# Attention steps of half a quad, with swapped head groups, a separate bank for transposed maxima, and the first attention's row mask added by VectorE

## What was changed

The two score banks and the two banks of the attentions' values (`ps_x`) become two score banks, one bank `ps_v` for the values and projections of both attentions, and one bank `ps_r` for the transposed maxima. The loops run over steps, two for each position. The maxima of the step before are transposed behind each round and added on half the partitions, and each half of a quad waits for its own addition only. The order of head groups alternates with the position. The key scores' mask is multiplied ahead of the wait for the addition, and the row scores' mask of A is added by VectorE in the instruction that takes the maximum. Normalising an attention's values moves behind VectorE's addition and side job. Many side jobs move by one to three steps and to other banks (three such moves are shown). The core of the diff:

```diff
-        ps_x = {k: psum(f"ps_x_{k}") for k in (A, C)}
+        ps_v = psum("ps_v")
+        ps_r = psum("ps_r")
+        def group(quad, half):
+            return (PLACE[quad] - 1 + half) % 2
...
+        def previous_half(step):
+            pos, half = divmod(step - 1, 2)
+            return quad_of(pos + 1), half
...
         def pe_wait_maximum(pe, q, half):
-            n = number(q)
+            wait(pe, max_taken, half_number(q, half))
...
-        def pe_maximum_scores(q, half, j, qt):
+
+        def pe_maximum_scores(q, j, qt):
             r = slice(32 * j, 32 * j + 32)
             return nc.tensor.matmul(row_scores[:, j % 2, qt * SEQ:(qt + 1) * SEQ], queries(q)[r, qt * P:(qt + 1) * P],
-                                    keys(q)[r, :], start=(qt == 0), stop=(q.kind == C and qt == QT - 1))
+                                    keys(q)[r, :], start=(qt == 0), stop=(qt == QT - 1))
...
-                pe.wait_ge(max_added, n + 1)
...
+        def pe_mask(bank, q):
+            nc.tensor.matmul(bank, ident_b[:, :], mask_bf[:, q.b % 2, 1, :], start=True, stop=False)
 
         def pe_round(pe, now, then, half):
             if then is not None:
                 pe_wait_maximum(pe, then, half)
             if now is not None:
                 pe_wait_scores(pe, now, half)
-            of_then, of_now = (0, 2) if half == 0 else (2, 0)
+                if now.kind == A:
+                    for n in range(2):
+                        pe_mask(key_scores[:, n, :], now)
+                pe.wait_ge(max_added, half_number(now, half) + 1)
             for t in range(QT):
                 if then is not None:
-                    for j in (of_then, of_then + 1):
-                        ins_then = pe_maximum_scores(then, half, j, t)
+                    for j in heads_of(group(then, half)):
+                        ins_then = pe_maximum_scores(then, j, t)
                 if now is not None:
-                    for j in (of_now, of_now + 1):
-                        ins_now = pe_scores(now, half, j, t)
-            if then is not None and then.kind == A:
-                for n in range(2):
-                    ins_then = nc.tensor.matmul(row_scores[:, n, :], ident_b[:, :], mask_bf[:, then.b % 2, 0, :],
-                                                start=False, stop=True)
-            if now is not None and now.kind == A:
-                for n in range(2):
-                    ins_now = nc.tensor.matmul(key_scores[:, n, :], ident_b[:, :], mask_bf[:, now.b % 2, 1, :],
-                                               start=False, stop=True)
+                    for j in heads_of(group(now, half)):
+                        ins_now = pe_scores(now, j, t)
             if then is not None:
                 ins_then.then_inc(max_scores, 1)
             if now is not None:
                 ins_now.then_inc(scores_ready, 1)
 
-        def pe_maximum_rows(pe, q):
-            pe.wait_ge(max_taken, 2 * number(q) + 2)
+        def pe_maximum_rows(pe, q, half):
+            n = half_number(q, half)
+            pe.wait_ge(max_taken, n + 1)
+            wait(pe, max_added, n)
             for qt in range(QT):
-                ins = nc.tensor.matmul(row_scores[:, 0, qt * P:(qt + 1) * P], row_max[q.kind][q.par][:, qt, :], ident[:, :],
+                ins = nc.tensor.matmul(ps_r[:, qt * P:(qt + 1) * P], row_max[q.par][MAX_TILE[q, half]][:, qt, :], ident[:, :],
                                        start=True, stop=True, is_transpose=True)
             ins.then_inc(max_rows, 1)
...
-            bank, v = ps_x[q.kind], v_op[q.kind]
-            pos = values_place(q.kind, q.b, q.c)
+            bank, v = ps_v, v_op[q.kind]
+            step = values_step(q.kind, q.b, q.c)
             pe.wait_ge(exp_done, 2 * last + 2)
-            wait(pe, norm_done, normalised_by(q.kind, pos - 1))
+            wait(pe, norm_done, chunk_number(q.kind, q.b, q.c))
             if q.kind == A:
...
         def pe_layers(pe):
-            for pos in range(FIRST, LAST):
-                i, k = divmod(pos, 8)
+            for step in range(2 * FIRST, 2 * LAST):
+                pos, half = divmod(step, 2)
                 now, then, past = quad_of(pos), quad_of(pos + 1), quad_of(pos - 1)
+                maximised, of_half = previous_half(step)
                 if now is not None or then is not None:
-                    pe_round(pe, now, then, 0)
-                if past is not None and past.par == 1:
+                    pe_round(pe, now, then, half)
+                if maximised is not None:
+                    pe_maximum_rows(pe, maximised, of_half)
+                if half == 1 and past is not None and past.par == 1:
                     pe_values(pe, past)
-                pe_side(pe, i, 2 * k)
-                if now is not None or then is not None:
-                    pe_round(pe, now, then, 1)
-                pe_side(pe, i, 2 * k + 1)
-                if then is not None:
-                    pe_maximum_rows(pe, then)
+                pe_side(pe, *divmod(step, 16))
...
-            of = row_max[q.kind][q.par][:, :, :].rearrange("p t (j r) -> p j t r", j=4)[:, 2 * half:2 * half + 2, :, first]
-            if q.kind == A:
-                nc.vector.tensor_reduce(of, row_scores[:, :, :].rearrange("p j (t k) -> p j t k", t=QT), AX_X, ALU.max
-                                        ).then_inc(max_taken, 1)
-                return
-            m = C_NUMBER[q]
-            ve.wait_ge(ld[f"bias_q{m % 2}"], 16 * (m // 2 + 1))
+            g = group(q, half)
+            of = row_max[q.par][MAX_TILE[q, half]][:, :, :].rearrange("p t (j r) -> p j t r", j=4)[:, 2 * g:2 * g + 2, :, first]
+            if q.kind == C:
+                m = C_NUMBER[q]
+                ve.wait_ge(ld[f"bias_q{m % 2}"], 16 * (m // 2 + 1))
+            else:
+                ve.wait_ge(S["mask_ready"], q.b + 1)
             for j in range(2):
                 for qt in range(QT):
+                    added = (bias_q[:, C_NUMBER[q] % 2, 2 * g + j, qt, :] if q.kind == C
+                             else mask_bf[:, q.b % 2, 0, qt * SEQ:(qt + 1) * SEQ])
                     ins = nc.vector.tensor_tensor_reduce(
-                        row_scores[:, j, qt * SEQ:(qt + 1) * SEQ], row_scores[:, j, qt * SEQ:(qt + 1) * SEQ], bias_q[:, m % 2, 2 * half + j, qt, :],
+                        row_scores[:, j, qt * SEQ:(qt + 1) * SEQ], row_scores[:, j, qt * SEQ:(qt + 1) * SEQ], added,
                         1.0, -3.0e38, ALU.add, ALU.max, of[:, j, qt:qt + 1])
             ins.then_inc(max_taken, 1)
 
-        def ve_add_maximum(ve, q):
-            ve.wait_ge(max_rows, number(q) + 1)
-            nc.vector.tensor_tensor(queries(q), row_scores[:, 0, 0:SEQ], queries(q), ALU.add).then_inc(max_added, 1)
-
-        def heads_of(half):
-            return slice(2 - 2 * half, 4 - 2 * half)
...
+            g = group(q, half)
+            r = slice(64 * g, 64 * g + 64)
+            ve.wait_ge(max_rows, half_number(q, half) + 1)
+            nc.vector.tensor_tensor(queries(q)[r, :], ps_r[r, 0:SEQ], queries(q)[r, :], ALU.add).then_inc(max_added, 1)
...
         def ve_normalise(ve, q):
             n = chunk_number(q.kind, q.b, q.c)
             ve.wait_ge(pv_done, n + 1)
-            nc.vector.reciprocal(sum_inv[:, :], ps_x[q.kind][:, SEQ:2 * SEQ]).then_inc(inv_ready, 1)
-            ve.wait_ge(inv_ready, n + 1)
             if q.c == 0:
                 wait(ve, S["wa_out"] if q.kind == A else S["wo_out"], q.b)
-            nc.vector.tensor_tensor(attnT[q.kind][:, q.c, :], ps_x[q.kind][:, 0:SEQ], sum_inv[:, :],
+            nc.vector.reciprocal(attnT[q.kind][:, q.c, :], ps_v[:, SEQ:2 * SEQ]).then_inc(inv_ready, 1)
+            ve.wait_ge(inv_ready, n + 1)
+            nc.vector.tensor_tensor(attnT[q.kind][:, q.c, :], ps_v[:, 0:SEQ], attnT[q.kind][:, q.c, :],
                                     ALU.mult).then_inc(norm_done, 1)
...
-            if s == 3 and r in BATCHES:
+            if s == 2 and r in BATCHES:
                 ve.wait_ge(S["wa_out"], r + 1)
                 ve.wait_ge(S["x_biased"], r + 1)
...
-            if s == 7 and r in BATCHES:
+            if s == 5 and r in BATCHES:
                 ve.wait_ge(S["had_out"], r + 1)
...
-            if s == 11 and r in BATCHES:
+            if s == 8 and r in BATCHES:
                 ve.wait_ge(S["tern_out"], r + 1)
...
         def ve_layers(ve):
-            for pos in range(FIRST, LAST):
-                i, k = divmod(pos, 8)
+            for step in range(2 * FIRST, 2 * LAST):
+                pos, half = divmod(step, 2)
                 now, then, past = quad_of(pos), quad_of(pos + 1), quad_of(pos - 1)
-                for half in range(2):
-                    if then is not None:
-                        ve_take_maximum(ve, then, half)
-                    if now is not None and now.kind == C:
-                        ve_add_bias(ve, now, half)
-                    if half == 0:
-                        ve_side(ve, i, 2 * k)
```

(131 more changed lines are left out.)

81 lines of the change are left out of this document (36 added, 45 removed).

## What the kernel has to compute

```python
# A: keys and values are the context; mask is 0 or 1
scores = jnp.einsum('bhqd,bhkd->bhqk', qr, kr) * scale
scores = jnp.where(padding_mask == 0, jnp.float32(-1000000000.0), scores)
probs = jax.nn.softmax(scores, axis=-1)
x = x + (probs @ v) @ W.T + b
# quantised product
x = x + quantize(layernorm(x) @ H) @ ternary(weight).T
# C: q, k, v are projections; bias is 8 x 16 x 256 x 256
scores = jnp.einsum('bhqd,bhkd->bhqk', q, k) / math.sqrt(DK) + bias
o = softmax(scores) @ v
x = x_q + o @ Wo.T
x = layer_norm(x + gelu(layer_norm(x) @ W1.T + b1) @ W2.T + b2)
# then the routed expert layer over all 2048 tokens
```

## Where the time went without the edit

| what | before |
|---|---|
| median of three runs | 1172.48 us |
| profiled execution, its own time | 1171.72 us |
| span of the profiled execution | 1169.9 us |
| mean granted TensorE clock, of full speed | 0.876 |
| busy: PE, DVE, ACT, POOL | 898.6, 625.2, 383.3, 281.3 us |
| chain that ended last: PE, DVE, issue, ACT | 64%, 19%, 6%, 5% |
| PE busy from 240 to 400, 400 to 560, 560 to 720 us | 128.06, 131.03, 130.36 us of 160 |
| DVE busy in the same three stretches | 93.94, 95.93, 89.24 us |

### Profiler output for the unedited kernel

The page is one execution under the profiler, slowest core; times in us unless marked ns, Lnnn a source line. Parts: engine busy times, 40 slices in busy tenths (PEclk is TensorE's granted clock), DMA queues, the critical chain, the costliest instruction groups (busy, mean ns, idle before and its releaser), DMA issues.

```text
span 1169.9 us, 17735 instructions
## 1 busy us (share of the span) xinstructions
PE 898.6 (77%) x7209; PEld 626.9 (54%) x7209; DVE 625.2 (53%) x1436; ACT 383.3 (33%) x589; POOL 281.3 (24%) x258
## 2 busy tenths in 40 slices
PE   3778777787887888789788788777674229999996
PEld 1334443454554555556455455555353228899985
DVE  3424555555565557556656655836421755667442
ACT  0212222222521522332252251231211005776663
POOL 2201110020012103103100210210121124777762
PEclk9968988888998898899889888898887558999998
DMA  9101532322332223233232232423000403555542
GB/s 299 44 23 32 207 137 84 132 104 80 129 137 85 95 101 135 95 111 129 77 127 104 77 113 87 184 91 141 21 17 22 142 19 95 131 127 136 147 82 25
DMA packets 47694, 120.55 MB, mean 103 GB/s; under 512 B 4736, under 2 KB 33920, under 8 KB 39424
## 3 DMA queue, kind: packets, MB, share of 16 engines
q1 hardware_dynamic: 41472, 111.06, 27.7%
q0 software_dynamic: 6144, 8.39, 4.0%
HBM read 111.05 MB, written 8.39 MB: 102 GB/s over the span
## 4 chain that ended last, share of the span: by engine, by line
PE 64%; DVE 19%; issue 6%; ACT 5%; POOL 2%; DMA 1%; SPq 0%; POOLq 0%; DVEq 0%; ACTq 0%
PE row_scores L320 12%; PE ps_x_C L396 6%; PE ps_x_A L396 5%; PE row_scores L1147 4%; DVE sum_inv L561 4%; PE ps_m L413 4%; PE ps_m L405 4%; PE row_scores L355 4%; PE ps_x_A L1164 3%; PE ps_x_C L1164 3%; PE ps_m L287 3%; DVE row_scores L536 3%; DVE probs L554 3%; DVE row_max_A L529 2%; PE key_scores L359 2%
## 5 line engine op out<-in xcount | busy, mean ns | idle before, releaser
L536 DVE CUSTOM_DVE_ANT_0 row_scores<-row_scores,bias_q 128x256 f32<-128x256 f32 x256 | 100.7, 456 | 133.0 <-PE row_scores L320 133.0
L710 ACT ACTIVATE probs<-probs 128x1024 f32<-128x1024 f32 x64 | 67.6, 1057 | 311.3 <-DVE probs L554 311.3
L529 DVE TENSOR_REDUCE row_max_A<-row_scores 128x4 f32<-128x1024 f32 x64 | 78.5, 1226 | 149.3 <-PE row_scores L355 149.3
L707 ACT ACTIVATE probs<-key_scores 128x1024 f32<-128x1024 f32 x64 | 65.5, 1024 | 212.4 <-PE key_scores L359 212.4
L320 PE MATMUL row_scores<-k_op_c,q_op_C 32*128 32x256 f32 x512 | 83.4, 447 | 52.0 <-DVE q_op_A L543 37.4
L320 PE MATMUL row_scores<-k_op_a,q_op_A 32*128 32x256 f32 x512 | 83.7, 448 | 46.0 <-DVE q_op_C L543 32.4
L320 PEld LDWEIGHTS row_scores<-k_op_c,q_op_C 32*128 32x128 f32 x512 | 52.6, 209 | 72.5 <-DVE q_op_A L543 43.6
L337 PE MATMUL key_scores<-q_op_A,k_op_a 32*128 32x256 f32 x512 | 86.9, 464 | 5.1 <-DVE q_op_A L543 4.0
L337 PE MATMUL key_scores<-q_op_C,k_op_c 32*128 32x256 f32 x512 | 83.3, 448 | 6.7 <-DVE q_op_C L543 6.7
L320 PEld LDWEIGHTS row_scores<-k_op_a,q_op_A 32*128 32x128 f32 x512 | 51.4, 204 | 66.7 <-DVE q_op_C L543 37.2
L554 DVE TENSOR_TENSOR probs<-key_scores,bias_k 128x1024 f32<-128x1024 f32 x64 | 77.9, 1217 | 12.0 <-PE key_scores L337 12.0
(11 more groups left out here) (230 smaller groups left out, 2089.1 us busy)
## 6 DMA issues: line engine op xcount, KB each, us to landing
bias_q<-in_bias_q SPq DMA_DIRECT2D x32, 1024.0 KB, 5.0
bias_k<-in_bias_k SPq DMA_DIRECT2D x32, 1024.0 KB, 4.9
w1e<-in_w1e SPq DMA_DIRECT2D x8, 1024.0 KB, 5.1
w2e<-in_w2e SPq DMA_DIRECT2D x8, 1024.0 KB, 6.3
k_op_a<-in_k_a SPq DMA_DIRECT2D x32, 128.0 KB, 2.2
mask_int<-in_mask SPq DMA_DIRECT2D x8, 512.0 KB, 5.6
v_op_A<-in_v_a SPq DMA_DIRECT2D x8, 512.0 KB, 5.6
w<-in_w SPq DMA_DIRECT2D x2, 1024.0 KB, 8.8
```

Source lines behind the costliest of these rows:

```text
L529: nc.vector.tensor_reduce(of, row_scores[:, :, :].rearrange("p j (t k) -> p j t k", t=QT), AX_X, ALU.max).then_inc(max_taken, 1)
L536: ins = nc.vector.tensor_tensor_reduce(row_scores[:, j, qt * SEQ:(qt + 1) * SEQ], row_scores[:, j, qt * SEQ:(qt + 1) * SEQ], bias_q[:, m % ...
L707: nc.scalar.activation(of, key_scores[:, :, :], ACT.Exp).then_inc(exp_done, 1)
L710: nc.scalar.activation(of, of, ACT.Exp).then_inc(exp_done, 1)
```

## Measured

The edit saved 8.0% of the run time.

The changed kernel took 1075.5 us, the median of four runs (1073.57 to 1081.28), against 1171.18 us before (1166.06 to 1172.68). The ratio is 0.9198, with a 95% interval of 0.9152 to 0.9244. The profiled execution took 1076.04 us, and its span is 1074.1 us. The mean granted clock went from 0.876 to 0.892.

What follows compares the result with a forecast made beforehand. The prediction took TensorE as the busier engine in the attention layers, stopping for VectorE at nearly every position. Its terms, 85 + 40 + 10 - 25 - 20 = 90 us, gave 1082 us, between 1035 and 1145 us.

Steps and rivals of the forecast that it cites:

- way to the other side: Attention layers: VectorE becomes the limit, the engines still taking turns through maximum, bias and addition; about 1195 us, slower 0.10.
- The waits, 85 us: Attention layers: three fifths of about 143 us of TensorE's waits for addition, maxima's transposes and gelu go, 85 us.
- The row mask, 40 us: A's row scores: the mask leaves TensorE, about 0.7 us per half quad, 46 us for 64, of which 40 counted.
- The key mask, 10 us: Key scores on TensorE: the mask moves ahead of a wait, saving 10 us.
- VectorE's side, 25 us: VectorE in the layers: A's longer maxima add 22 us, doubled additions 27 us; 25 of these 49 us on the path.
- new waits, 20 us: Attention layers: several VectorE side jobs want a product of the same step and all values share one bank; 20 us.
- the normalising leaves the way to the addition: VectorE's order in the layers: normalising no longer holds up the addition; counted within the 85 us, no size of its own.

## Looking back

### Why the prediction was right in its sum and wrong in some of its terms

The main cause is that the change puts a whole step between taking a half quad's maxima and needing them, in a bank of their own. With that undone and all else kept (VectorE's mask, half steps, the early key mask, the side jobs), the kernel took 1185.3 us in place of 1075.5 us. With the own bank given back, but the transposes still in the step of the maxima, it took 1135.1 us. So the bank is worth 50.2 us and the delay 59.6 us, and the change as a whole 95.7 us.

**What bounds the layers.** The prediction said that TensorE is the busier engine and stops for VectorE at nearly every position. This held: up to the router TensorE was busy 689.3 us before and VectorE 473.6 us, and TensorE was idle 216.1 us. The prediction's way to the other side, the two engines taking turns with VectorE's added work in the chain, was put at 1195 us; it did not come true, but with the delay and the bank taken away the time came near it, at 1185.3 us.

**The waits, 85 us.** Three fifths of 143 us of waits (for the addition, ahead of the transposes, for the gelu) were to go. In these lines TensorE waited 137.5 us before and 58.3 us after, so 79 us went, close to the 85. But they did not all leave TensorE's time. Its waits ahead of the rounds for VectorE's additions, maxima and bias were 100.6 us before and 94.7 after, as 37.1 us of them now stand at the key mask. What the prediction lacked is on the other side: with the row mask left on TensorE, all other parts together gave 107.7 us (1171.6 to 1063.9 us). Of TensorE's time in the layers 69.5 us came from less idling (216.1 to 146.6 us) and 37.3 us from a lower busy time, with no matmul left out. The prediction had no term for the second. The granted clock points to where it came from: a mean of 0.88 before and 0.93 in that run, where the same matmuls of A's key scores took a mean of 425 ns in place of 464. An example of the kernel before, the windows around one wait for the addition (columns: stretch, length, busy of PE, PEld, DVE, ACT, POOL, clock, DMA share, GB/s):

```profile
425.00:427.70 2.70, 0.44 (x2) 0.20 (x2) 2.67 (x6) 0.06 (x1) 0.00 (x0) 1.00 0.68 206
427.70:429.70 2.00, 1.91 (x18) 1.25 (x19) 0.48 (x2) 0.00 (x0) 1.26 (x1) 0.78 0.74 311
429.70:432.80 3.10, 3.10 (x13) 2.25 (x11) 2.36 (x2) 0.46 (x1) 0.00 (x0) 0.59 0.00 0
```

TensorE does 0.44 us of work in 2.70 us, and in the two stretches after that the clock falls to a mean of 0.78 and 0.59 of full speed, that is mostly to 1.2 GHz at the last, while TensorE is busy throughout. A's output product stands in that stretch: over all the layers its matmuls took 541 ns in the mean before and 387 ns after.

```profile
L287 PE MATMUL ps_x_A<-w_a,attnT_A 128*128 128x256 f32 x64 | 23.9, 541 | 0.0
```

```profile
L305 PE MATMUL ps_v<-w_a,attnT_A 128*128 128x256 f32 x64 | 15.6, 387 | 5.8 <-DVE attnT_C L592 5.8
```

The same place in the profile after, where TensorE waits only 0.98 us ahead of the product (the product is in the second stretch), and the clock stays at 2.4 GHz:

```profile
371.00:379.50 8.50, 7.38 (x104) 3.94 (x102) 6.42 (x22) 1.02 (x1) 2.23 (x3) 1.00 0.55 190
379.50:381.60 2.10, 2.07 (x11) 1.84 (x12) 2.10 (x9) 0.00 (x0) 0.00 (x0) 1.00 0.03 8
```

The Trainium skill (TensorE: Matmul & The Clock Gate, What's actually happening) puts it so: "the default state is throttled, and activity releases the throttle". The trace agrees in kind: the fall from 1.00 to 0.78 and 0.59 stands behind the idle stretch. That the clock gave the 37.3 us is a reading of these numbers; no run took the clock by itself.

**The row mask, 40 us.** This is the term that failed. The prediction took the busy time of the mask matmuls, 46 us, for time that would leave the path, and counted 40; with its part of the 25 us for VectorE (22 of 49, so about 11) the move was forecast to give about 29 us. Added by VectorE as the only change to the old kernel, the mask gave 19.3 us (1171.6 to 1152.2 us): TensorE's busy time fell by only 25.8 us, and its idle time rose by 7.6 us, of which 5.2 are its wait for A's longer maximum ahead of the transposes (13.9 to 19.1 us). In the new schedule the move costs: with the mask put back on TensorE alone the kernel took 1063.9 us, 11.6 us less than with the whole change. VectorE then had 20.8 us less to do, and TensorE's waits for it ahead of the rounds fell from 94.7 to 80.2 us, while 128 more matmuls raised TensorE's busy time by 10.6 us at most (some matmuls of the change have no record). That so many cost so little goes with a higher clock, 0.93 in place of 0.90; how much each of the two gave was not taken apart.

**The key mask, 10 us.** It was worth 20.1 us: behind the wait for the addition instead of ahead of it, the kernel took 1095.6 us.

**VectorE's side, 25 us, and new waits, 20 us.** The added work was sized well: 50.1 us more busy time in the layers against 49 forecast. What of it lies on the path was not taken apart, except for the mask above. The new waits were put down to the side jobs and to the shared bank of the values. TensorE's three largest waits at that bank (8.0 us for the gelu, 5.8 and 4.5 us for the normalised values) add to 18.3 us, but a wait for the gelu was there before; the 37.1 us at the key mask are larger and were in no term. What the single bank costs was not tried by itself. The prediction also said that the normalising leaves the way to the addition, without a price; that was worth more than it sounded. With the normalising put back in front, the kernel took 1135.1 us, 59.6 us more, and TensorE's waits for the addition rose from 50 to 99 us. This overlaps with the worth of the delay and doesn't add to it: the two and the bank would come to 169 us. The 128 more transposes of the maxima had no term at all, and were not isolated; nor were the half steps, the order of the head groups and the moved side jobs.

**The sum.** It came to 1082 us against 1075.5 us measured, and the range held it, because two errors met. Everything but the row mask was forecast at about 61 us (90 less 29) and gave 107.7 us; the row mask was forecast at about 29 us and cost 11.6 us. That the sum came out so close is luck.

### What to carry to other kernels

In a loop in which two engines hand work to and fro, first look for a result that is needed in the very step that makes it: a bank of its own and one step of delay were worth 110 us here, and only while nothing that waits stands in front of it in the queue. Work moved from the busier engine to the other is worth what it does to the chain, not its busy time: the same mask move was worth 19 us in the old schedule and cost 12 us in the new one. So when a change makes one engine run ahead, test the older moves again one by one.

### What the runs showed of the hardware

Half the partitions do not make VectorE's addition cheaper: 64 partitions took 419 ns in the mean, 128 had taken 418 to 420 ns, so splitting it in two doubles its cost, from 26.8 to 53.6 us. One of the two kinds before, and after:

```profile
L543 DVE TENSOR_TENSOR q_op_C<-row_scores,q_op_C 128x256 f32<-128x256 f32 x32 | 13.4, 420 | 16.8 <-PE row_scores L369 16.8
```

```profile
L567 DVE TENSOR_TENSOR q_op_C<-ps_r,q_op_C 64x256 f32<-64x256 f32 x64 | 26.8, 419 | 1.0
```

Taking matmuls out shortened TensorE's busy time by less than their own line: with 47.1 us of mask matmuls gone from the old kernel it was 25.8 us shorter. Two things can be seen in the records. Matmuls of different lines overlap: the lines of the kernel before add to 889.5 us in the 905.4 us of the layers, where TensorE was busy 689.3 us. And the clock was 0.87 in place of 0.88, and A's row matmuls became slower, from 448 to 464 ns. Putting the mask matmuls back into the new schedule raised the clock from 0.90 to 0.93 in the layers; why is open, as no run took the clock by itself.
